# Attention in four streams, with head features in 32x32 tiles and the state product in four tiles

## What was changed

Jobs now take their turns in four streams of two batches each, and a slot holds three jobs: the projections, features and sums of `a`, the scores, outputs and first residual of `p` (the job before), and the feed-forward of `f` (two before); VectorE ends a fourth one, `g`. The groups of small products are cut into parts and put between products of 128 partitions. Keys and queries are each projected, copied to SBUF with their bias, and the head features are made of sixteen 32x32 tile products of 512 columns in place of four of 128x128; queries are stored a quarter further round, so that their tiles lie beside the diagonal. The state product writes to exchanged halves for half of the blocks, so that it uses four 64x64 tiles in place of two, and Wo is loaded a second time with halves exchanged. The mask of the queries is now the bias of the exponential. Two of the four masked copies of the keys go from VectorE to ScalarE, as does the normalisation of a group's first input. The preparation of `wu` is dropped.

```diff
+KEYS_BY_VECTOR, KEYS_BY_SCALAR = (0, 1), (2, 3)
...
+    put("feature", np.where((p // M // HQ == np.arange(HQ + 1)[None, :]) | (np.arange(HQ + 1)[None, :] == HQ), LN_FEATURE, OFF))
...
+        JOBS = STREAMS * L * HALVES * 2
...
+                def masked_keys(a):
+                    dve.wait_ge(feat_taken, a.n * 4 + KEY_FEATURES)
+                    for b in KEYS_BY_VECTOR:
+                        last = nc.vector.tensor_scalar(kb[a.s][:, :, b, :], kf[a.s][:].rearrange("p (j i) -> p j i", i=SUB),
+                                                       cst(k, "mask_b")[:, b:b + 1], None, ALU.mult)
+                    last.then_inc(values_placed, 1)
...
+                def keys_in(a):
+                    act.wait_ge(kqv_ready, a.n * 3 + KEYS)
+                    nc.scalar.activation(sqk[a.s], bank(a.s, 0), ACT.Square, bias=col(BK, a.l), scale=SCALE).then_inc(kqv_taken, 1)
+                    nc.scalar.activation(ks[a.s], bank(a.s, 0), ACT.Identity, bias=col(BK, a.l), scale=SCALE).then_inc(kqv_taken, 1)
+
+                def queries_in(a):
+                    act.wait_ge(kqv_ready, a.n * 3 + QUERIES)
+                    nc.scalar.activation(qs[a.s], bank(1 - a.s, 0), ACT.Identity, bias=col(BQ, a.l), scale=SCALE).then_inc(kqv_taken, 1)
+                    nc.scalar.activation(sqq[a.s], bank(1 - a.s, 0), ACT.Square, bias=col(BQ, a.l), scale=SCALE).then_inc(kqv_taken, 1)
...
+                def query_features(a):
+                    for i in range(HQ):
+                        last = nc.scalar.activation(qa[a.s][:, :, i, :], bank(a.s, 3).rearrange("p (j i) -> p j i", i=SUB), ACT.Exp,
+                                                    bias=cst(k, "feature")[:, i:i + 1])
+                    last.then_inc(feat_taken, 1)
+
...
+                def masked_keys(a):
+                    act.wait_ge(feat_taken, a.n * 4 + KEY_FEATURES)
+                    for b in KEYS_BY_SCALAR:
+                        last = nc.scalar.activation(kb[a.s][:, :, b, :], kf[a.s][:].rearrange("p (j i) -> p j i", i=SUB), ACT.Copy,
+                                                    scale=cst(k, "mask_b")[:, b:b + 1])
+                    last.then_inc(feat_taken, 1)
+
...
-                def feature_weights():
-
-                    for i in two:
-                        for l in range(L):
-                            last = nc.tensor.transpose(k.psum[:, (i * L + l) * D:(i * L + l + 1) * D], k.w4[:, (WQ, WK)[i], l, :], ident)
-                    last.then_inc(wu_ready, 1)
...
+                def queries(a, p):
+                    if p:
+                        pe.wait_ge(weight_ready, p.n * 2 + 2)
+                    mm(bank(1 - a.s, 0), k.w4[:, WQ, a.l, :], xT[:], start=True, stop=True).then_inc(kqv_ready, 1)
...
+                def head_features(a, table, of_keys, of_queries, start):
+                    for r in quads:
+                        o = (r + 1) % 4
+                        mm(bank(a.s, 2)[quad(r), :], table[quad(r), quad(r)], of_keys[quad(r), :], start=start, stop=not start, skip_group_check=True)
+                        last = mm(bank(a.s, 3)[quad(r), :], table[quad(o), quad(o)], of_queries[quad(o), :], start=start, stop=not start, skip_group_check=True)
+                    return last
+
+                def features(a, p):
+                    if p:
+                        pe.wait_ge(att_ready, p.n * 2 + 1)
+                    pe.wait_ge(kqv_taken, a.n * 5 + QUERIES_IN)
+                    head_features(a, k.omega[:, a.l, :], ks[a.s], qs[a.s], True)
+                    pe.wait_ge(kqv_taken, a.n * 5 + QUERIES_SQUARED)
+                    head_features(a, cst(k, "half"), sqk[a.s], sqq[a.s], False).then_inc(feat_ready, 1)
+
...
-                def carried(s):
-
-                    for g in range(NSUB):
-                        for h in two:
-                            mm(bank(1 - s, 2 + g // 8)[half_of(h), g % 8 * GW:(g % 8 + 1) * GW], qa[s][half_of(h), g, 2 * h:2 * h + 2, :].rearrange("p a i -> p (a i)"),
-                               state[s][half_of(h), :, g], start=(g % 8 == 0), stop=False, skip_group_check=True)
-
...
+                def carried(p, i):
+                    if i == 0:
+                        pe.wait_ge(state_ready, p.n + 1)
+                        if p.n > 1:
+                            pe.wait_ge(hid_taken, (p.n - 1) * FT)
+                    else:
+                        pe.wait_ge(carried_first, p.n + 1)
+                    for j in range(GC):
+                        for c in (i, 3 - i):
+                            g = 4 * c + j
+                            for h in two:
+                                last = mm(bank(1 - p.s, 2 + c // 2)[half_of((h + c) % 2), g % 8 * GW:(g % 8 + 1) * GW],
+                                          qa[p.s][half_of(h), g, 2 * h:2 * h + 2, :].rearrange("p a i -> p (a i)"),
+                                          state[p.s][half_of(h), :, g], start=(i == 0 and j == 0), stop=False, skip_group_check=True)
+                    if i == 0:
+                        last.then_inc(carried_first, 1)
+
...
+                def slot(a, p, f):
+                    if p:
+                        scores(p, 0, 0)
                     if a:
-                        s, n, l = a.s, a.count, a.l
-                        pe.wait_ge(xT_taken, n * 2 + 1)
-                        mm(bank(s, 0), k.w4[:, WK, l, :], xT[s][:], start=True, stop=True).then_inc(kvq_ready, 1)
-                        mm(bank(s, 1), k.wv[:, l, :], xT[s][:], start=True, stop=True).then_inc(kvq_ready, 1)
+                        transposed_input(a)
+                    if p:
+                        scores(p, 0, 1)
+                        scores(p, 1, 0)
+                    if a:
+                        values(a)
+                    if p:
+                        scores(p, 1, 1)
+                    if a:
+                        keys(a)
+                    if p:
+                        carried(p, 0)
+                        weighed(p, 0, 0)
+                    if a:
+                        values_turned(a)
+                    if p:
+                        carried(p, 1)
                     if f:
-                        output_weights(f, 0)
-                        output_weights(f, 1)
+                        feed_forward_in(f, 0)
+                    if p:
+                        weighed(p, 0, 1)
                     if a:
-                        mm(bank(s, 2), wu[1][:, l, :], xT[s][:], start=True, stop=False)
-                        pe.wait_ge(kq_taken, n * 2 + 1)
-                        mm(bank(s, 2), cst(k, "half"), sqk[s][:], start=False, stop=True).then_inc(feat_ready, 1)
-                        mm(bank(s, 0), k.w4[:, WQ, l, :], xT[s][:], start=True, stop=True).then_inc(kvq_ready, 1)
-                        mm(bank(1 - s, 3), wu[0][:, l, :], xT[s][:], start=True, stop=False)
-                        pe.wait_ge(vk_taken, n * 3 + 1)
-                        for c in range(GC):
-                            last = nc.tensor.transpose(bank(s, 1)[:, c * P:(c + 1) * P], vT[s][:, c * P:(c + 1) * P], ident)
-                        last.then_inc(vtok_ready, 1)
-                        pe.wait_ge(vk_taken, n * 3 + 2)
-                        for c in range(GC):
-                            last = nc.tensor.transpose(bank(s, 2)[:, c * P:(c + 1) * P], kf[s][:, c * P:(c + 1) * P], ident)
-                        last.then_inc(kt_ready, 1)
-                        pe.wait_ge(kq_taken, n * 2 + 2)
-                        mm(bank(1 - s, 3), cst(k, "half"), sqq[s][:], start=False, stop=True).then_inc(feat_ready, 1)
+                        queries(a, p)
+                    if p:
+                        weighed(p, 1, 0)
+                        weighed(p, 1, 1)
                     if f:
-                        pe.wait_ge(hn_ready, f.count + 1)
-                        for c in range(GC):
-                            last = nc.tensor.transpose(bank(f.s, 2)[:, c * P:(c + 1) * P], hn[f.s][:, c, :], ident)
-                        last.then_inc(hT_ready, 1)
+                        feed_forward_in(f, 1)
+                        feed_forward_in(f, 2)
                     if a:
-                        pe.wait_ge(cols_scaled, 1)
-                        pe.wait_ge(v1_ready, n + 1)
-                        pe.wait_ge(vk_taken, n * 3 + 3)
-                        sums(s, 0)
-                        sums(s, 1)
+                        features(a, p)
+                    if p:
+                        output_weights(p, 0)
+                        output_weights(p, 1)
                     if f:
-                        pe.wait_ge(hT_taken, f.count + 1)
-                        for c in range(GC):
-                            if a and c == 3:
-                                pe.wait_ge(queries_ready, n * 2 + 1)
-                            mm(bank(f.s, c), k.w1[:, f.l, c * P:(c + 1) * P], hT[f.s][:], start=True, stop=True).then_inc(hid_ready, 1)
+                        feed_forward_in(f, 3)
```

(100 more changed lines are left out.)

598 lines of the change are left out of this document (327 added, 271 removed).

## The computation

```python
def favor(x, omega):
    dh = x.shape[-1]
    m = 2 * omega.shape[-1]
    xs = x * dh ** (-0.25)
    u = jnp.einsum('bshd,dm->bshm', xs, omega)
    h = 0.5 * jnp.sum(xs * xs, axis=-1, keepdims=True)
    return jnp.concatenate([jnp.exp(u - h), jnp.exp(-u - h)], axis=-1) * m ** (-0.5)
...
def step(carry, qkv):
    Sst, zst = carry
    qi, ki, vi = qkv
    Sst = Sst + ki[..., :, None] * vi[..., None, :]
    zst = zst + ki
    num = jnp.einsum('bhm,bhmd->bhd', qi, Sst)
    den = jnp.einsum('bhm,bhm->bh', qi, zst) + ATTN_EPS
    return ((Sst, zst), num / den[..., None])
...
q = (out @ Wq[l] + bq[l]).reshape(B, S, N_HEAD, dh)
k = (out @ Wk[l] + bk[l]).reshape(B, S, N_HEAD, dh)
v = (out @ Wv[l] + bv[l]).reshape(B, S, N_HEAD, dh)
Qf = favor(q, omega[l])
Kf = favor(k, omega[l])
a = causal_linear_attention(Qf, Kf, v).reshape(B, S, D)
a = a @ Wo[l] + bo[l]
h = layer_norm(out + a, ln1_g[l], ln1_b[l])
y = jax.nn.relu(h @ W1[l] + bf1[l]) @ W2[l] + bf2[l]
out = layer_norm(h + y, ln2_g[l], ln2_b[l])
```

## Where the time went without the edit

| what | before |
|---|---|
| median of the runs | 1801.85 us |
| the profiled execution, its span (no other time of it is given; it is not one of the three runs) | 1828.0 us |
| TensorE busy (matmul) | 1571.7 us, 86% |
| VectorE busy | 1443.5 us, 79% |
| ScalarE busy | 935.3 us, 51% |
| GpSimd busy | 698.6 us, 38% |
| attention products run, from and to | about 560 to 1735 us of the span |

### One profiled run, no edit

The page is one execution under the profiler, slowest core; times in us unless marked ns, Lnnn a source line. Parts: engine busy times, 40 slices in busy tenths (PEclk is TensorE's granted clock), DMA queues, the critical chain, the costliest instruction groups (busy, mean ns, idle before and its releaser), DMA issues.

```text
span 1828.0 us, 65037 instructions
## 1 busy us (share of the span) xinstructions
PE 1571.7 (86%) x27934; PEld 1150.5 (63%) x27934; DVE 1443.5 (79%) x3906; ACT 935.3 (51%) x1958; POOL 698.6 (38%) x620
## 2 busy tenths in 40 slices
PE   6777365399969999999999999999999999999853
PEld 4344254399946677776667777666677667777542
DVE  4998566766658888888888888888888988888864
ACT  4887476366524444445544444554444544444373
POOL 0777636345513234215224323423321522431354
PEclk9888655599969999999999999999999999999876
DMA  9730012333200000000000000100000000000437
GB/s 264 145 100 1 21 50 90 97 102 101 83 13 14 3 9 9 15 3 14 15 3 13 16 3 8 20 3 9 9 15 3 14 15 3 11 6 3 109 102 233
DMA packets 88606, 79.69 MB, mean 44 GB/s; under 512 B 22416, under 2 KB 77040, under 8 KB 88064
## 3 DMA queue, kind: packets, MB, share of 16 engines
q1 hardware_dynamic: 70736, 46.17, 9.6%
q0 software_dynamic: 10848, 25.70, 4.9%
q10 hardware_dynamic: 6736, 3.66, 0.7%
HBM read 46.74 MB, written 34.01 MB: 44 GB/s over the span
## 4 chain that ended last, share of the span: by engine, by line
PE 50%; DVE 13%; ACT 4%; issue 2%; DMA 1%; DVEq 1%; POOL 0%; another core or an unknown queue 0%; POOLq 0%; ACTq 0%
PE psum L1965 8%; PE psum L1890 8%; PE psum L1859 4%; PE psum L1868 4%; PE psum L1928 2%; PE psum L1934 2%; PE psum L1882 2%; PE psum L1936 2%; PE psum L1875 2%; PE psum L1937 2%; PE psum L1938 2%; PE psum L1948 2%; PE psum L1847 2%; DVE at_kb L1543 2%; PE psum L1929 2%
## 5 line engine op out<-in xcount | busy, mean ns | idle before, releaser
L1890 PE MATMUL psum<-attn_w,at_qa 128*128 128x128 f32 x1536 | 197.6, 282 | 0.0
L1752 POOL TENSOR_TENSOR at_xres<-at_xn,attn_rows 128x512 f32<-128x512 f32 x32 | 40.9, 1277 | 394.2 <-DVE at_xn L368 394.2
L1965 PE MATMUL psum<-at_vT,attn_w 128*128 128x512 f32 x384 | 180.6, 614 | 6.8 <-ACT at_vT L1697 5.8
L1890 PEld LDWEIGHTS psum<-attn_w,at_qa 128*128 128x128 f32 x1536 | 179.6, 192 | 6.1 <-issue 0.7
L1543 DVE TENSOR_SCALAR at_kb<-at_kf,const 128x512 f32<-128x512 f32 x192 | 178.4, 989 | 0.0
L1757 POOL TENSOR_TENSOR at_xn<-at_sqk,attn_rows 128x512 f32<-128x512 f32 x48 | 63.6, 1326 | 202.8 <-DVE at_sqk L368 202.8
L1549 DVE STREAM_TRANSPOSE at_vb<-at_vT 32x512 uint32<-32x512 uint32 x192 | 134.7, 701 | 1.9
L1669 ACT ACTIVATE at_qa<-at_qf,const 128x512 f32<-128x512 f32 x192 | 127.6, 714 | 1.6
L1713 ACT ACTIVATE at_qa<-psum,attn_bf 128x512 f32<-128x512 f32 x192 | 122.1, 678 | 10.6 <-PE psum L1965 5.4
L1565 DVE TENSOR_TENSOR at_weights<-psum,const 128x1024 f32<-128x1024 f32 x96 | 115.6, 1204 | 11.3 <-PE psum L1859 11.3
L361 ACT ACTIVATE at_rstd<-at_mv,const 128x4 f32<-128x4 f32 x96 | 28.1, 292 | 184.3 <-DVE at_mv L349 184.2
(11 more groups left out here) (308 smaller groups left out, 3884.2 us busy)
## 6 DMA issues: line engine op xcount, KB each, us to landing
ex_rows<-sorted_x SPq DMA_DIRECT2D x71, 129.0 KB
ti_rows<-tile_rows SPq DMA_DIRECT2D x8, 640.0 KB
x<-in_L_attn_x SPq DMA_DIRECT2D x8, 512.0 KB, 7.3
tile_rows<-in_L_attn_x SPq DMA_DIRECT2D x8, 512.0 KB
x<-token_y POOLq DMA_DIRECT2D x8, 512.0 KB
tile_y<-ti_rows SPq DMA_DIRECT2D x16, 192.0 KB
out<-x ACTq DMA_DIRECT2D x12, 256.0 KB
expert_w<-in_L_ffn_w SPq DMA_DIRECT2D x1, 2048.0 KB, 14.2
```

Source lines behind the costliest of these rows:

```text
L1890: last = mm(bank(f.s, 1)[:, c * D:(c + 1) * D], hidden[f.s][:, t, c * P:(c + 1) * P], k.w2[:, f.l, t, :], start=(t == 0 and c == 0), stop= ...
L1965: mm(bank(f.s, c), k.w1[:, f.l, c * P:(c + 1) * P], hT[f.s][:], start=True, stop=True).then_inc(hid_ready, 1)
```

## On the chip

Faster: a run takes 2.7% less time than it did.

The change makes the kernel faster: 1752.16 us, the median of four runs (1751.44 to 1753.58), beside 1801.5 us for the kernel before. The ratio is 0.9732, with a 95% interval of 0.9713 to 0.975. That is 49 us less, where 112 us had been forecast; the time lies inside the stated range, near its slow end.

A forecast was written before the change was run, and what follows sets the result against it. TensorE was taken to bound the kernel; 1.72 us and 1.1 us saved less 0.4 us make net 2.4 us in each of 48 slots, 115 us, less some 3 us for the added slot: 1690 us, range 1645 to 1765.

The forecast's parts named there:

- The two products: Head features in two rounds of eight tiles save 1.72 us a slot; state product in four tiles saves 1.1 us.
- The price of the order: On TensorE, more frequent changes of tile size cost 0.4 us per slot, judged from input transposes of 0.82 against 0.60 us.
- The other engines allow this: In a slot of 21.9 us, VectorE needs 18.8 us and ScalarE under 15 us.
- The added slot: Filling one more slot and dropping the preparation of weights roughly cancel, with some 3 us left as cost.
- What bounded the kernel before: TensorE, busy 291 of 300 us from 1000, bounds the kernel where the change acts, so its time is what counts.
- The rival, eight tiles acting like two: Features take 6.9 us instead of 3.44, the slot grows by 2.7 us, to 1930 us; chance of slower 0.09.

The follow-up runs named there:

- the grouped order: The kernel after with TensorE's order alone changed, small products grouped into 10 changes between large and small tiles a slot in place of 20: 1692.94 us.
- one cut in the scores: The kernel after with small products grouped and the input transposes put between the two halves of the scores: 1685.25 us.

## Afterwards

### Why the forecast had the direction right and the size wrong

The forecast said: TensorE bounds each slot (one turn of the loop, with the work of one job; there are 48); the head features get 1.72 us shorter in 32x32 tiles and the state product 1.1 us in four tiles, changes of tile size take 0.4 us back, 2.4 us a slot; filling an added slot is about free; 1690 us. Measured were 1752.16 us, from 1801.5 us.

**The main cause.** The new order spreads the small products among the large ones, and this costs far more than the 0.4 us allowed. The slot shrank by 1.50 us (24.84 to 23.34), not 2.4, and the third job in flight costs 23 us at the end. 47 distances of 1.50 us are 70 us; less 23 us, 47 us, beside the measured 49. With the small products put back into fewer groups and nothing else changed, as many as in the kernel before, the kernel after took 1692.94 us, 59 us less, at a slot of 22.17 us.

**The two products: right, a little too large.** Eight 32x32 tiles did run at once; the features take 1.87 us, 1.61 less. The state product takes 1.34 us, 0.88 less. Together that is 0.33 us short of the forecast. With the features put back alone the kernel took 1816.83 us, with the state product put back alone 1801.45 us, so they carry 65 and 49 us in this order of work.

**The price of the order: mis-sized.** This step, 0.4 us a slot for more changes of tile size, is where most was lost. A slot has twenty changes between 128x128 and smaller tiles in place of ten. Score, projection and first feed-forward products grew by 0.31, 0.48 and 0.23 us a slot, the others shrank by 0.21: 0.81 us net, and idle grew by 0.19 us. With ten changes a slot again, the kernel after gained 59 us, 1.17 us a slot: 0.9 us on TensorE's own products, 0.3 us of idle. So of these 59 us some 14 us are a wait that went, and not the changes themselves. The forecast's evidence, a transpose of 0.82 us between small products where others take 0.60 us, shows the cost of two changes on one large product alone; the small products between pay as well (32 records of the scores 0.63 us, 64 in one piece 0.98 us). The trace shows 0.09 us a change by the grouped order, and 0.21 us where scores and feed-forward were cut in the kernel before. The Trainium skill, "TensorEngine Tiling (Array Packing)", section "Key Properties", says that a change of tiling mode drains the engine; a cost at such changes agrees with it, a drain as such no trace here shows.

That the regrouped kernel's 1692.94 us lies so near the forecast 1690 us is in part luck: the 23 us at the end and the shorter gain of the products stand against changes that cost nothing extra there.

**"The other engines allow this": wrong by order, not by busy time.** VectorE is busy for 80% of the stretch (240.67 of 300 us), and yet the value projection waits 0.74 us a slot for its second residual sum, since that stands behind a scan of 2.4 us. With the scan put behind the sum the kernel took 1714.94 us, 37 us less. Not all of this is a loss against the kernel before, whose idle lay elsewhere: idle as a whole grew by 0.19 us a slot, some 9 us. The scan took 1.43 us before; with GpSimd's residual passes cut to a quarter it takes 1.44 us again and the kernel 1722.16 us. The forecast used busy shares where it needed to follow which of VectorE's results TensorE asks for first.

**The added slot: mis-sized.** It was held against the dropped preparation at 3 us net. From the last value projection to the end the kernel after takes 154 us (1598.0 to 1751.8), seven variants of the kernel before with the same end take 130 to 132 us: 23 us. All of it lies ahead of the last feed-forward product, which starts 66.5 us behind that projection in place of 43.3 us. The preparation gave back a few us at most, as the first projection starts at 500.8 us beside 501 to 504 us. Moving VectorE's weight copies out of the way there gave 3 us.

**What bounded the kernel before: too simple.** Four tiles for the state product, alone in the kernel before, gave 1796.1 us, ratio 0.9994 (0.9977 to 1.001). The product got 0.8 us shorter, and of this 0.42 us a slot came back as idle and 0.15 us on the transposes of the next input; the slot got 0.13 us shorter (24.84 to 24.72). Most of the new idle is a wait for the normalisation of the next job's input, which with two streams is the result of the same slot's feed-forward. Taking two masked copies of the keys off VectorE didn't free the gain (1787.76 us with two tiles, 1791.36 us with four). Nor did a shorter mask of the scores, 0.8 us a step: 1811.08 and 1810.4 us, both slower than the kernel before. There the wait for the normalisation went, and the scores waited for VectorE's masked state instead, which the profile lists as issue; the scores start 0.10 us behind its end each time. So 97% busy with little waiting didn't mean that a shorter product shortens the slot: where TensorE came earlier, VectorE's results often didn't.

**The idle that stays unexplained.** In the kernel before with four tiles, issue idle at the weighed values rose too: from 4.8 to 12.1 us in 900 alone, from 3.8 to 9.7 us in 700 with the two masked copies left out, and to 15.7 us with the short masks. With four tiles, all of these stalls come at record 193 to 195 of a block of 256 matmuls and weight loads (counted from 0), as do all the stalls of the grouped orders (16.3 us in 900, 7.7 us with one cut in the scores). So it is something that recurs every 256 instructions of TensorE; what it is, and why most blocks pass free of it, no run shows. In the kernel after, with the small products spread, there was none, and 4.2 us with GpSimd's residual passes cut. This is what spreading buys, and it is less than the changes cost.

**The other side.** The rival, eight tiles acting like two for 1930 us, didn't occur.

### What to carry to other kernels

Count the changes between tile sizes on TensorE as a term of their own, on both sides of the change: here 0.1 to 0.2 us each, so small products are best kept in a few runs, long enough to save changes and cut once where idle without a releaser appears. Where the profile puts idle down to issue, look at what ended just before it on the other engines, and at its place in the count of TensorE's instructions, before it is called a limit of issue. Before a shorter product is counted as a shorter slot, follow what stands behind it: the next input's chain must be shorter too. A deeper pipeline costs its extra slot once, here as much as 0.5 us in each of 48 slots.

### What the runs showed of the hardware

- Products in 32x32 tiles of 512 columns run eight at a time, two on each row group: sixteen float32 ones in 1.87 us, where one of 128x128 takes 0.86 us. Two 64x64 tiles gave 2.2 us for 32 products of 36 columns, four 1.34 to 1.5 us.
- GpSimd's tensor_tensor passes slow some VectorE instructions. In the kernel before, copies of the keys with a mask take 0.47 us alone and 1.11 to 2.25 us beside such a pass; in the kernel after the scan takes 2.0 to 3.7 us beside one, and 1.43 us without (kernel before). One scan started 0.13 us behind a pass of 1.27 us and took 2.43 us, near the rest of the pass and its own 1.43 us together. It goes the other way too: with the passes cut to a quarter, one that starts with a scan takes 1.66 to 1.69 us beside 0.46 us alone, and the scan 1.43 us. The Trainium skill, "GPSIMD Engine Reference", section "1. Specifications", names SBUF interfaces shared with VectorE for instructions with two SBUF inputs or in a two-port mode; the scan, with two SBUF inputs, agrees. For the copy, with one, no trace shows the mode. The cost moves with the order of work: after the change the copies meet no such pass and the scan always does.
- TensorE's idle without a releaser, but for stalls of 0.3 us or less at the sums of the kernel before, was two things here: up to 2.2 us before the scores, each time ended 0.10 us behind VectorE's masked state, and up to 1.5 us at record 193 to 195 of a block of 256 matmuls and weight loads, counted from 0 (all 16 stalls of the grouped order from 600 to 1500 us, none in the kernel after).
